# Three fp32r passes for the context product of a two-stage graph block, with its splits on ScalarE, VectorE and GpSimd and another order of calls

## What was changed

The masked exponentials `att` are now made in place in `u` and split in `att_hi` (ScalarE) and `att_lo` (VectorE). `h_lin` is split in `hlin_hi` (ScalarE) and `hlin_lo` (GpSimd). The context product makes three fp32r passes over them. The order of the calls is another on every engine and in the queue of transfers, and so is the rota of the banks. In the first step the adjacency is loaded ahead of the weights of the two graph layers' later parts, and the low halves of the last 12 chunks of weights are made by GpSimd in place of VectorE. The waits follow the new buffers.

```diff
 
 
 BANK_TILES = [
-    [Tile("scores", (1,), 1), Tile("ctx", (1, 0), 5), Tile("qk", (2,), 0), Tile("scores", (0,), 0)],
-    [Tile("scores", (1,), 1), Tile("n", (0, 2), 3), Tile("scores", (0,), 0)],
-    [Tile("n", (1, 1), 5), Tile("scores", (1,), 1), Tile("hlin", (1, 1), 5), Tile("qk", (1,), 0),
-     Tile("scores", (0,), 0)],
+    [Tile("scores", (1,), 1), Tile("ctx", (1, 0), 5), Tile("scores", (0,), 0)],
+    [Tile("scores", (1,), 1), Tile("qk", (2,), 0), Tile("scores", (0,), 0)],
     [Tile("scores", (1,), 1), Tile("ctx", (1, 1), 5), Tile("scores", (0,), 0)],
-    [Tile("hlin", (1, 0), 5), Tile("oT", (0,), 1), Tile("n", (1, 0), 4)],
-    [Tile("ctx", (0, 1), 4), Tile("oT", (1,), 2), Tile("v", (1,), 1), Tile("hlin", (0, 1), 3)],
-    [Tile("n", (1, 2), 5), Tile("u", (1,), 5), Tile("n", (0, 1), 3), Tile("qk", (0,), 0), Tile("u", (0,), 3),
-     Tile("v", (0,), 0)],
-    [Tile("n", (0, 0), 3), Tile("hlin", (0, 0), 3), Tile("ctx", (0, 0), 3)],
+    [Tile("scores", (1,), 1), Tile("qk", (1,), 0), Tile("scores", (0,), 0)],
+    [Tile("n", (0, 0), 3), Tile("hlin", (1, 1), 5), Tile("hlin", (0, 0), 3), Tile("u", (0,), 3), Tile("ctx",
+     (0, 0), 3)],
+    [Tile("oT", (1,), 2), Tile("v", (1,), 1), Tile("v", (0,), 0), Tile("n", (1, 1), 4), Tile("n", (1, 2), 4)],
+    [Tile("n", (0, 1), 3), Tile("qk", (0,), 0), Tile("oT", (0,), 1), Tile("ctx", (0, 1), 3)],
+    [Tile("u", (1,), 5), Tile("n", (0, 2), 3), Tile("hlin", (0, 1), 3), Tile("n", (1, 0), 4), Tile("hlin", (1,
+     0), 4)],
 ]
 
 
...
         u = sb("u", [P, G, N])
-        att = sb("att", [P, G, N])
+        att_hi = sb("att_hi", [P, G, N], F32R)
+        att_lo = sb("att_lo", [P, G, N], F32R)
         hlin = sb("hlin", [P, G, D + ONES])
+        hlin_hi = sb("hlin_hi", [P, G, D + ONES], F32R)
+        hlin_lo = sb("hlin_lo", [P, G, D + ONES], F32R)
         inv_att = sb("inv_att", [P, G])
...
                 if g.first:
+                  if part == 0:
                     load_weights(sp, range(0, CHUNKS_QK, 2))
-                    load_weights(sp, range(CHUNKS_QK, CHUNKS))
+                    load_weights(sp, range(CHUNKS_QK, CHUNKS1))
+                  else:
+                    load_weights(sp, range(CHUNKS1, CHUNKS))
                     sp.dma_start(blin[:], blin_rows).then_inc(consts_loaded, 16)
                     sp.dma_start(ln0[:], ln0_cols).then_inc(consts_loaded, 16)
...
             def body(ahead, now, behind, leaving, last, past, gone):
                 if ahead: load_xT(ahead)
                 if ahead: more_weights(ahead, 0)
-                if past: load_adj1(past, 1)
-                if leaving: load_adj1(leaving, 0)
-                if leaving: keep_x1(leaving)
-                if behind: load_x(behind)
                 if behind: park_o(behind, 1)
+                if last: park_y(last)
+                if ahead: load_adj0(ahead)
+                if ahead: more_weights(ahead, 1)
                 if behind: fetch_o(behind, 1)
-                if last: park_y(last)
+                if last: fetch_y(last)
                 if now: park_probs(now, 0)
-                if last: fetch_y(last)
+                if gone: store(gone)
+                if now: load_x(now)
                 if past: load_x1(past)
-                if gone: store(gone)
-                if ahead: load_adj0(ahead)
                 if now: fetch_probs(now, 0)
+                if last: load_adj1(last, 1)
                 if behind: park_x1(behind)
                 if now: park_probs(now, 1)
                 if behind: fetch_x1(behind)
                 if now: park_o(now, 0)
                 if now: fetch_probs(now, 1)
                 if now: fetch_o(now, 0)
+                if behind: load_adj1(behind, 0)
+                if behind: keep_x1(behind)
 
             schedule(sp.Fori, body)
...
             nc.gpsimd.sem_inc(pool_consts, 1)
 
+            for c in range(CHUNKS1, CHUNKS):
+                pool.wait_ge(w_hi_ready, c + 1)
+                nc.gpsimd.tensor_tensor(w_lo[:, c // FB, c % FB], stage[c], w_hi[:, c // FB, c % FB].bitcast(F32),
+                                        ALU.subtract).then_inc(w_lo_late, 1)
...
+            def hlin_low(g, l, b):
+                pool.wait_ge(hlin_hi_ready[l].sem, g.value(hlin_hi_ready[l], b + 1))
+                nc.gpsimd.tensor_tensor(hlin_lo[:, b], hlin[:, b], hlin_hi[:, b].bitcast(F32), ALU.subtract) \
+                    .then_inc(hlin_split[l].sem, 1)
...
             def body(ahead, now, behind, leaving, last, past, gone):
+                if last: std1_power(last, 0)
+                if gone: rstd2_power(gone)
+                if past: hlin_low(past, 1, 0)
+                if past: hlin_low(past, 1, 1)
                 if leaving: gates(leaving, 0)
-                if last: std1_power(last, 0)
-                if past: gates(past, 1)
-                if gone: rstd2_power(gone)
                 if behind: rstd0_power(behind)
+                if leaving: hlin_low(leaving, 0, 0)
+                if last: gates(last, 1)
+                if leaving: hlin_low(leaving, 0, 1)
                 if past: std1_power(past, 1)
...
-            w_high(0, CHUNKS1)
+                    w_high(CHUNKS0 + part * CHUNKS_PART, CHUNKS0 + (part + 1) * CHUNKS_PART if part < FB - 1 else CHUNKS)
+
+            w_high(0, CHUNKS0)
             act.wait_ge(bq_scaled, 1)
 
...
+                act.wait_ge(att_ready[l].sem, g.value(att_ready[l], 1))
+                wait_layer_before(act, g, l, ctx_done, G)
+                nc.scalar.activation(att_hi[:], u[:], ACT.Identity).then_inc(att_hi_ready[l].sem, 1)
+
+            def hlin_high(g, l, b):
+                act.wait_ge(hlin_ready[l].sem, g.value(hlin_ready[l], b + 1))
+                wait_layer_before(act, g, l, ctx_done, b + 1)
+                nc.scalar.activation(hlin_hi[:, b], hlin[:, b], ACT.Identity).then_inc(hlin_hi_ready[l].sem, 1)
 
...
                                          ACT.Identity).then_inc(h1T_hi_ready.sem, 1)
 
             def body(ahead, now, behind, leaving, last, past, gone):
-                if past: copy_n(past, 1, 0)
                 if last: make_z(last, 0, 0)
                 if last: make_z(last, 0, 1)
-                if past: copy_n(past, 1, 1)
                 if past: copy_n(past, 1, 2)
+                if past: hlin_high(past, 1, 0)
                 if now: exp_scores(now, 0, 0)
                 if now: exp_scores(now, 0, 1)
                 if now: exp_scores(now, 0, 2)
-                if past: exp_gates(past, 1)
                 if leaving: copy_n(leaving, 0, 0)
                 if leaving: copy_n(leaving, 0, 1)
+                if past: exp_gates(past, 1)
+                if leaving: copy_n(leaving, 0, 2)
+                if past: hlin_high(past, 1, 1)
                 if now: exp_scores(now, 1, 0)
+                if past: att_high(past, 1)
                 if now: exp_scores(now, 1, 1)
                 if now: exp_scores(now, 1, 2)
-                if past: make_z(past, 1, 0)
+                if last: relu_h1(last)
+                if leaving: hlin_high(leaving, 0, 0)
                 if ahead: copy_qk(ahead, 0)
                 if ahead: more_weights(ahead, 0)
-                if past: make_z(past, 1, 1)
-                if leaving: copy_n(leaving, 0, 2)
-                if last: relu_h1(last)
+                if last: h1_high(last)
                 if ahead: copy_qk(ahead, 1)
                 if ahead: more_weights(ahead, 1)
+                if past: make_z(past, 1, 0)
                 if ahead: copy_qk(ahead, 2)
                 if ahead: more_weights(ahead, 2)
-                if last: h1_high(last)
+                if leaving: hlin_high(leaving, 0, 1)
+                if past: make_z(past, 1, 1)
                 if leaving: exp_gates(leaving, 0)
+                if last: copy_n(last, 1, 0)
+                if leaving: att_high(leaving, 0)
                 if behind: x1T_high(behind, 0)
+                if last: copy_n(last, 1, 1)
                 if behind: x1T_high(behind, 1)
 
...
                 if g.first:
-                    w_low((0, CHUNKS1)[part], (CHUNKS1, CHUNKS)[part])
-                    if part == 0:
-                        dve.wait_ge(consts0_loaded, 48)
-                        nc.vector.tensor_scalar(bqk[:, 0], bqk[:, 0], Q_SCALE, None, ALU.mult).then_inc(bq_scaled, 1)
-
+                    w_low(0, CHUNKS0)
+                    dve.wait_ge(consts0_loaded, 48)
+                    nc.vector.tensor_scalar(bqk[:, 0], bqk[:, 0], Q_SCALE, None, ALU.mult).then_inc(bq_scaled, 1)
+                    w_low(CHUNKS0, CHUNKS1)
 
             def split_x(g):
...
             def weigh(g, l):
                 dve.wait_ge(exp_ready[l].sem, g.value(exp_ready[l], 1))
-                wait_layer_before(dve, g, l, ctx_done, G)
-                nc.vector.tensor_tensor(att[:], u[:], adj1[l][:], ALU.mult).then_inc(att_ready[l].sem, 1)
+                nc.vector.tensor_tensor(u[:], u[:], adj1[l][:], ALU.mult).then_inc(att_ready[l].sem, 1)
+
```

(118 more changed lines are left out.)

## The program it belongs to

```python
x = layernorm(x + attention(x, adj))              # 12 heads, adj as mask and bias
h = x
for l in range(2):
    m_left = h @ W_left[l].T                       # W_right likewise
    m_right = h @ W_right[l].T
    u_left = (h @ m_left.T) / temper
    u_right = (h @ m_right.T) / temper
    u = u_left * adj_tri + u_left * diag_mask + u_right * adj_tri.T
    e = exp(u) * adj
    attention = e / (sum(e, axis=2) + 1e-10)
    h_lin = h @ W_lin[l].T + b_lin[l]
    ctx = attention @ h_lin
    h = relu(layer_norm(ctx, ln_a[l], ln_b[l]))
return layernorm(x + h)
```

## Where the time went without the edit

| what | value |
|---|---|
| time, median of 3 runs | 2517.72 us |
| time of the profiled execution | 2516.62 us |
| span of the profiled execution | 2514.9 us |
| TensorE busy | 2459.4 us, 98% |
| VectorE busy | 2212.3 us, 88% |
| ScalarE busy | 1576.1 us, 63% |
| GpSimd busy | 524.5 us, 21% |
| TensorE in the chain that ended last | 94% |
| the context matmul's line in that chain | 6% |

### Its profile

The page is one execution under the profiler, slowest core; times in us unless marked ns, Lnnn a source line. Parts: engine busy times, 40 slices in busy tenths (PEclk is TensorE's granted clock), DMA queues, the critical chain, the costliest instruction groups (busy, mean ns, idle before and its releaser), DMA issues.

```text
span 2514.9 us, 85299 instructions
## 1 busy us (share of the span) xinstructions
PE 2459.4 (98%) x26648; PEld 2311.8 (92%) x26648; DVE 2212.3 (88%) x7836; ACT 1576.1 (63%) x5468; POOL 524.5 (21%) x655
## 2 busy tenths in 40 slices
PE   6899999999999999999999999999999999999996
PEld 5899999999999999999999999999999999999985
DVE  5788988988988989989889889889899889889885
ACT  5566666666666666666666666666666666666653
POOL 0011221221221221221221221211212212212223
PEclk7999999999999999999999999999999999999998
DMA  5777777777777677677677677677777777777762
GB/s 190 222 223 216 209 229 211 207 234 208 208 234 210 202 234 210 203 231 213 204 227 216 204 224 218 208 218 217 216 215 214 222 214 207 229 210 207 228 189 73
DMA packets 373446, 531.44 MB, mean 211 GB/s; under 512 B 107408, under 2 KB 299408, under 8 KB 373392
## 3 DMA queue, kind: packets, MB, share of 16 engines
q1 hardware_dynamic: 372528, 529.96, 71.2%
q10 hardware_dynamic: 864, 0.79, 0.1%
HBM read 304.09 MB, written 226.49 MB: 211 GB/s over the span
## 4 chain that ended last, share of the span: by engine, by line
PE 94%; DVE 2%; DMA 2%; SPq 1%; issue 1%; POOL 0%; ACT 0%; POOLq 0%; DVEq 0%; ACTq 0%
PE ps L974 24%; PE ps L975 23%; PE ps L976 23%; PE ps L1063 8%; PE ps L1082 6%; PE ps L1024 4%; PE ps L1037 4%; SPq L383 1%; DMA probsT<-probs_area 0%; SPq L325 0%; DVE scored L750 0%; DMA o<-o_area 0%; DMA adj<-in_adj 0%; DVE w_lo L681 0%; POOL res L530 0%
## 5 line engine op out<-in xcount | busy, mean ns | idle before, releaser
L974 PE MATMUL ps<-hT_hi,w_lo 128*128 128x256 f32 x2304 | 686.9, 298 | 4.9 <-DVE hT_lo L718 4.9
L975 PE MATMUL ps<-hT_lo,w_hi 128*128 128x256 f32 x2304 | 642.1, 279 | 0.0
L976 PE MATMUL ps<-hT_hi,w_hi 128*128 128x256 f32 x2304 | 641.5, 278 | 0.0
L581 ACT ACTIVATE scored<-scored,neg_max 128x128 f32<-128x128 f32 x1536 | 593.6, 391 | 40.9 <-DVE inv_sum L774 34.3
L601 ACT ACTIVATE nT<-ps 128x512 f32<-128x512 f32 x384 | 230.1, 599 | 472.5 <-PE ps L976 470.9
L974 PEld LDWEIGHTS ps<-hT_hi,w_lo 128*128 128x128 f32 x2304 | 434.4, 189 | 38.9 <-issue 21.7
L975 PEld LDWEIGHTS ps<-hT_lo,w_hi 128*128 128x128 f32 x2304 | 434.4, 189 | 16.9
L976 PEld LDWEIGHTS ps<-hT_hi,w_hi 128*128 128x128 f32 x2304 | 434.0, 188 | 0.0
L750 DVE CUSTOM_DVE_ANT_0 scored<-ps,bias 128x128 f32<-128x128 f32 x1536 | 336.3, 285 | 2.8 <-PE ps L1024 2.8
L974 PE MATMUL ps<-xT_hi,w_lo 128*128 128x256 f32 x1152 | 326.2, 283 | 7.0 <-DVE xT_lo L705 6.0
L976 PE MATMUL ps<-xT_hi,w_hi 128*128 128x256 f32 x1152 | 326.1, 283 | 0.0
(11 more groups left out here) (100 smaller groups left out, 5305.6 us busy)
## 6 DMA issues: line engine op xcount, KB each, us to landing
probs_area<-scored SPq DMA_DIRECT2D x512, 192.0 KB, 3.0
probsT<-probs_area SPq DMA_DIRECT2D x128, 768.0 KB, 4.9
xT_raw<-in_xT SPq DMA_DIRECT2D x64, 384.0 KB, 4.2
o_area<-turned SPq DMA_DIRECT2D x512, 48.0 KB, 1.7
o<-o_area SPq DMA_DIRECT2D x128, 192.0 KB, 3.3
x_nat<-in_x SPq DMA_DIRECT2D x64, 384.0 KB, 4.2
x1T_area<-turned SPq DMA_DIRECT2D x256, 96.0 KB, 2.2
x1T<-x1T_area SPq DMA_DIRECT2D x64, 384.0 KB, 3.1
```

The costliest lines, as they stand in the source:

```text
L581: last = nc.scalar.activation(scored[:, b, :, n], scored[:, b, :, n], ACT.Exp, bias=neg_max[:, b, n:n + 1], scale=-1.0, accum_out=row_sum[ ...
L974: nc.tensor.matmul(out_, a_lo, b_hi, start=start, stop=False)
L975: nc.tensor.matmul(out_, a_hi, b_lo, start=False, stop=False)
L976: return nc.tensor.matmul(out_, a_hi, b_hi, start=False, stop=stop)
```

## Forecast, written ahead of the run

The prediction took TensorE, busy for all of 1000 us in the steady stretch, to set the pace. It summed 2518 - 34 (contexts) + 6 (gaps) - 6 (start) + 2 (end) = 2486 us, between 2468 and 2512.

## Measured

The edit saved 0.78% of the run time.

The changed kernel takes 2498.2 us (median of 4 runs, 2495.72 to 2499.11) against 2517.39 for the kernel before. The ratio is 0.9922, with a 95% interval of 0.9908 to 0.9935: faster by 0.8%, about 19 us. The profiled executions span 2497.2 and 2514.9 us.

The account below looks back on a forecast made before the run.

Parts of the forecast that it names:

- The main cause of the gain: Context products on TensorE, which sets the pace: six fp32r passes replace two fp32 contexts, saving 0.27 us a pair, 34 us.
- Gaps in the steady stream: Steady state: a few late results from a slowed VectorE could open gaps in TensorE's stream, 6 us charged.
- the 100 that were allowed: VectorE's added load: about 50 us for 128 `att_low` subtractions, another 50 lost to GpSimd's operations.
- The start: First step: adjacency ahead of twelve weights ends VectorE's 8.2 us wait, and VectorE makes twelve fewer low halves; 6 us gained.
- The step that failed: End of the kernel: contexts come behind one more chain of copy and subtraction in each layer, 2 us lost.
- The strongest rival: Each step: GpSimd holds VectorE up 180 us, VectorE sets the pace, 2540 us; slower by over 0.2% had chance 0.11.

## Afterwards

### Why the prediction was right about the time and wrong about the end

2486 us was predicted (2468 to 2512), and 2498.2 was measured, faster as forecast, by 19 us and not by 32. By a reckoning on the traces (every distance between two matmul starts against the mean of its kind in steady steps), the 64 steps took 28.1 us less, the start 3.9 less, and the end 14.8 more.

**The main cause of the gain was right.** TensorE sets the pace, and the change shortens its stream: three fp32r passes take less of its time than one fp32 matmul. With everything of the change kept and only the context product put back to one fp32 matmul, the kernel took 2535.4 us against 2498.2, and a step 38.20 us against 37.55. A pair of contexts went from 1.31 to 1.05 us, where 1.04 was forecast; 128 pairs give 33 us. The new order by itself gains nothing: with it and the new start, but unsplit operands and one fp32 matmul, the kernel took 2532.8 us, longer than the kernel before.

**Gaps in the steady stream, 6 us charged: there are none.** TensorE is busy for 1000 of 1000 us, from 200 to 1200. VectorE's load did rise, but by 31 us in all (2212.3 to 2243.5), not by the 100 that were allowed. GpSimd does hold it up, as supposed. Its subtraction and the VectorE operation that meets it, in the changed kernel's timeline:
```profile
1809.63 1.02 POOL L542 TENSOR_TENSOR hlin_lo<-hlin,hlin_hi 128x386 fp32r<-128x386 f32 x1 [4.35 <-ACT hlin_hi L652]
...
1810.10 0.96 DVE L821 TENSOR_TENSOR res<-o,inv_sum 128x384 f32<-128x384 f32 x1
```

In the changed kernel's trace that VectorE operation takes 0.56 us in the 66 of 128 places where it meets no GpSimd operation on tensors, and 0.92 on average in the other 62; here it ends 0.4 us after GpSimd's. Its mean went from 561 to 733 ns, while the masking of the attention fell from 762 to 629. The Trainium skill's page "GPSIMD Engine Reference", section "1. Specifications", says that GpSimd shares its SBUF interfaces with VectorE and contends with VectorE instructions that have two SBUF inputs. The trace agrees: both operations have two, and the 0.96 us is such a case.

**The steady state was sized right by luck, two errors that cancel.** The prediction took 34 us off for the contexts and put 6 on for gaps, 28 in all, and 28.1 us is what the 64 steps got shorter. But the 6 us did not go into waits. Before, the 54 passes of the projections behind the two pairs of contexts in a step started 113 ns apart; in the changed kernel 36 do, and the other 18 are 118 ns apart: 18 times 5 ns in 64 steps is 6 us. Three passes put into the old order alone, without a wait in the steady state, showed it plainest. None of the 54 ran at 113 ns, and the step was 37.78 us, where the contexts' saving alone would give 37.49 or so. Why the passes go at one pace or the other stays open.

**The start: 6 us forecast, 4 measured.** VectorE's wait for the adjacency went from 8.2 us to nothing. With the old order of loads and of weight splits put back, the start lost 53.5 us against 48.4 (52.3 before). The prediction charged the new splits nothing here, but without them the same start lost less: 43.5 us with one fp32 matmul on unsplit operands, 45.9 with three passes on them.

**The step that failed is the end: 2 us were charged, and it lost 14.8.** The prediction counted one more copy and subtraction for each layer, sized them too low, and put the new order of calls at nothing. Why the order costs time there is argued and not tested call by call: once no new group comes in, steps hold fewer calls, and there is less to cover a wait. The changed kernel's waits at the end (in brackets TensorE's idle time before the row):
```profile
2376.05 0.41 PE L1022 MATMUL ps<-hlin_hi,att_lo 128*128 128x386 f32 x1 [1.34 <-issue]
...
2382.63 1.51 PE L1085 MATMUL ps<-probsT,v 128*32 128x128 f32 x24 [3.53 <-DMA probsT<-probs_area]
...
2410.09 0.41 PE L1022 MATMUL ps<-hlin_hi,att_lo 128*128 128x386 f32 x1 [1.31 <-issue]
...
2459.71 0.66 PE L1022 MATMUL ps<-hlin_hi,att_lo 128*128 128x386 f32 x1 [5.29 <-DVE att_lo L883]
...
2480.52 0.66 PE L1022 MATMUL ps<-hlin_hi,att_lo 128*128 128x386 f32 x1 [3.05 <-issue]
```

What stood before the 5.29 us, on ScalarE, VectorE and GpSimd (the same trace):
```profile
2457.47 0.23 ACT L641 ACTIVATE u<-rolled 32x64 f32<-32x64 f32 x1
2457.73 0.53 ACT L652 ACTIVATE hlin_hi<-hlin 128x386 fp32r<-128x386 f32 x1
2457.73 0.42 DVE L879 TENSOR_TENSOR u<-u,adj 128x256 f32<-128x256 f32 x1 [0.38 <-ACT u L641]
2458.19 0.42 ACT L647 ACTIVATE att_hi<-u 128x256 fp32r<-128x256 f32 x1
2458.33 1.00 POOL L542 TENSOR_TENSOR hlin_lo<-hlin,hlin_hi 128x386 fp32r<-128x386 f32 x1 [1.58 <-ACT hlin_hi L652]
2458.64 0.97 DVE L883 TENSOR_TENSOR att_lo<-u,att_hi 128x256 fp32r<-128x256 f32 x1 [0.48 <-ACT att_hi L647]
```

The masking ends at 2458.15 and the context starts at 2459.71: the split alone is 1.5 us of this wait, with the subtraction drawn out to 0.97 us beside a GpSimd operation. All waits over 0.4 us in the last 137 us (after 2360 us) add up to 19 us, against 9 before (2.04, 4.89 and three of 0.78). The rest of the loss is nearly all the clock. In the stretches of the lower clock, waits left out, the matmul starts lie 6.4 us further apart in all than they would in a steady step, against 1.9 before. TensorE's granted clock was the full 2.4 GHz until 2381 us. It fell to 1.2 GHz in each of the three waits over 3 us, first for 6.8 us from within the 3.53 us of waiting for the transposed probabilities; before, it stayed at full rate until 2482 us, and fell in the wait of 4.89 us. The Trainium skill's page "TensorE: Matmul & The Clock Gate", section "What's actually happening", says that the throttled state is the default and activity releases it. The trace agrees with that: the clock was back at full at 2388 us, with TensorE at work again since 2382.63.

Both parts of the change bring this on. With the new order and no split at all, the end lost 38.4 us against 28.6 before, and its last two pairs of contexts waited 3.85 and 1.81 us, where before they didn't wait. With the splits, the same two waited 5.29 and 3.05. With three passes on unsplit operands the old order lost 30.0 and the new one 35.4, and the splits brought that to 43.4; in the old order they brought it to 38.1. But with an fp32 context the order cost 9.8 and the splits only 0.6. So the order's share lies between 5 and 10 us and the splits' between 1 and 8. In the waits alone the two lie closer together. The same sum of waits over 0.4 us is, with an fp32 context, 9.3 us in the old order, 14.9 in the new one and 17.9 with the splits added; with three passes it is 8.8, 13.6 and 19.3. That is 5 to 6 us for the order and 3 to 6 for the splits, and how long the clock then stays low accounts for most of what is left. One wait comes with the order alone: every kernel of the new order waits 3.0 to 4.9 us for the transposed probabilities in the last 137 us, and no kernel of the old order waits for them there. The end's loss also varies by some 2 us between kernels with the same end (43.4 and 41.3). A finer division stays open, and so does which moved call costs most. One projection of h_lin no longer stands between the product for u and the context in the last steps, which would fit 1.6 us each time; that was not tested.

**The strongest rival did not come.** It was that GpSimd's operations hold VectorE up until it sets the pace, at 2540 us. VectorE was busy for 924 of 1000 us. The splits did make the kernel slower when they were put into the old order, 2675.6 us, but by waits of TensorE for the split operands in each step, not by VectorE's load. A part of the rival's mechanism shows there: layer 0's subtraction, drawn out to 1.16 us beside a GpSimd operation, ended 0.1 us before a context that had waited 1.52 us.

### What to carry to other kernels

Where one engine is busy all the time, a saving in its stream comes through (here 28 of 33 us, with other passes 6 us slower), and work put on engines beside it costs the steady state nothing as long as the order of calls leaves its results time. The same order should be checked in the steps that fill and empty the pipeline, where the calls that cover a wait are missing and a few us of waiting also cost the clock. To split a small difference, compare the length of a steady step and what start and end lose, and not the total alone.

### What the hardware showed unexpectedly

Runs of fp32r passes of one form, 256 columns each, back to back at full granted clock, go on at 113 ns in some places and at 118 in others, whole runs of 18 or 36 passes long, and the same in all steady steps looked at. Whether a run follows the contexts matters, but not by itself: behind an fp32 context it was 113 ns in the old order and 118 in the new one, and behind layer 0's three passes in the new order 113 with the low halves and 118 without them. It is worth up to 0.25 us of a step of 38 (54 passes, just under 5 ns each), 16 us in all, nearly what the whole change gained. No run here shows its cause.
